# Two neighbouring groups' score maxima split, transposed, copied and stacked together

## The edit

From the second item on (group 8 of 32), two neighbouring groups form a unit. The maxima of both are gathered in one buffer, split by four GpSimd operations on twice the columns, transposed by two TensorE transposes into 32 rows instead of 16, copied by one ScalarE copy and moved by one DMA of twice the rows. The first item keeps one group a unit, so there are 20 units instead of 32. An exponential step of a paired group waits for the move of the whole unit. Nearly all numbers in PLACES are new (only those of a few kinds are shown here, where it speaks of places), and the DMAs of units 14 and 15 are started on ScalarE's queue.

```diff
--- before.py
+++ after.py
@@ -46,6 +46,7 @@
 MAX_TERM = TERMS - 1
 MAX_PARTS = 4
 MAX_ROWS = 4 * MAX_PARTS
+PAIRED_FROM = 8
 COLUMNS = 5 * LAYERS + 3
...
-ROWS_ON_SYNC = (4, 5, 6, 7, 8, 9, 10, 11, 12, 13, 14, 15, 16, 17, 18, 19, 24, 25, 26, 27, 28, 29, 30, 31)
+ROWS_ON_SYNC = (4, 5, 6, 7, 8, 9, 10, 11, 12, 13, 16, 17, 18, 19)
...
-    ('exp',): (9.08, 9.44, 11.92, 13.21, 14.06, 15.64, 15.98, 17.37, 17.88, 19.50, 20.54, 21.53, 22.71, 23.28, 23.36,
...
-        115.45, 116.40, 117.87, 118.64, 119.82, 120.69, 121.35, 122.45, 124.12, 124.35, 124.43, 125.78, 126.43, 127.35,
-        127.95, 128.88, 129.77, 130.74, 131.33, 132.90, 133.72, 134.23, 134.89, 135.80, 136.29, 137.28, 138.53, 139.55,
-        139.81, 148.12, 150.86, 154.34, 154.87, 155.58, 159.02),
...
+    ('split_max',): (-46.57, -41.38, -29.09, -24.68, -13.61, 6.53, 9.18, 31.05, 37.37, 44.29, 57.57, 63.05, 81.88,
+        88.17, 92.76, 98.09, 108.46, 144.95, 144.96, 159.88),
+    ('max_t',): (5.31, 9.60, 14.64, 18.86, 23.08, 28.09, 32.27, 33.83, 42.22, 49.66, 58.01, 65.68, 82.95, 91.78, 99.52,
+        106.76, 117.00, 124.22, 133.20, 143.80),
+    ('exp',): (8.53, 10.92, 12.89, 13.54, 14.99, 16.58, 17.21, 18.43, 19.40, 20.63, 22.03, 22.81, 23.52, 24.87, 25.52,
...
+        114.93, 115.96, 117.45, 118.59, 119.67, 120.87, 123.08, 123.52, 125.15, 125.33, 126.96, 127.51, 128.47, 129.52,
+        130.60, 132.15, 132.46, 133.92, 134.08, 134.37, 135.63, 136.37, 138.71, 141.71, 142.47, 143.32, 144.90, 147.21,
+        148.03, 151.46, 151.57, 153.15, 156.16, 156.69, 158.35, 163.29),
...
@@ -219,6 +218,16 @@
 
 
 VEC_BANK, VEC_BEFORE = vec_banks()
+
+
+def unit_of(n):
+
+    return n if n < PAIRED_FROM else PAIRED_FROM + (n - PAIRED_FROM) // 2
+
+
+def unit_groups(u):
+
+    return range(u, u + 1) if u < PAIRED_FROM else range(2 * u - PAIRED_FROM, 2 * u - PAIRED_FROM + 2)
 
 
 def finished(kind, u):
@@ -307,10 +316,11 @@
         qk_stack = [sb(f"qk_stack{i}", [P, 2, HEADS // 2, TOK], BF16) for i in range(2)]
         q_stack, k_stack = [[stack[:, side] for stack in qk_stack] for side in range(2)]
         v_sb = [sb(f"v_sb{i}", [P, R, VROW]) for i in range(2)]
-        neg_max = sb("neg_max", [P, 2, HR, 2, 2])
-        max_parts = sb("max_parts", [P, 2, HR, 2, MAX_PARTS, 2], BF16)
-        max_rest = sb("max_rest", [P, HR, 2, 2])
-        max_rows = sb("max_rows", [MAX_ROWS, 2, HT], BF16)
+        neg_max = sb("neg_max", [P, 2, HR, 2, 4])
+        single_parts = sb("single_parts", [P, 2, HR, 2, MAX_PARTS, 2], BF16)
+        max_parts = sb("max_parts", [P, 2, HR, 2, MAX_PARTS, 4], BF16)
+        max_rest = sb("max_rest", [P, HR, 2, 4])
+        max_rows = sb("max_rows", [2 * MAX_ROWS, 2, HT], BF16)
         probs = sb("probs", [P, PBUF, 2, 2, HT])
         o_sb = sb("o_sb", [P, 2, 2, HT])
         l_inv = sb("l_inv", [P, 2, HR, HEADS])
@@ -473,13 +483,18 @@
             eng.wait_ge(qk_split[h], 3 * (u // 2) + 2)
             eng.tensor_tensor(part(u, 2), rest[:, h], part(u, 1), ALU.subtract).then_inc(qk_split[h], 1)
 
+        def parts_of(u):
+
+            return (single_parts if len(unit_groups(u)) == 1 else max_parts)[:, u % 2]
+
         def rows_in(eng, u):
 
-            half, g = divmod(u, 4)
+            groups = unit_groups(u)
+            half, g = divmod(groups[0], 4)
             item, _, _, h = half_of(half)
             eng.wait_ge(act_read, ACT_READ["max_t", u] + 1)
-            eng.dma_start(q_stack[item % 2][MAX_TERM::2 * TERMS, 2 * g:2 * g + 2, HT * h:HT * h + HT],
-                          max_rows[:, u % 2, :]).then_inc(rows_loaded[u % 2], 16)
+            eng.dma_start(q_stack[item % 2][MAX_TERM::2 * TERMS, 2 * g:2 * g + 2 * len(groups), HT * h:HT * h + HT],
+                          max_rows[0:MAX_ROWS * len(groups), u % 2, :]).then_inc(rows_loaded[u % 2], 16)
 
         def in_normal(eng, u):
 
@@ -680,7 +695,7 @@
             def score_exp(e):
                 item, h, g, kc, n = e // 32, e // 16 % 2, e // 4 % 4, e % 4, e // 4
                 if kc == 0:
-                    pe.wait_ge(rows_loaded[n % 2], 16 * (n // 2 + 1))
+                    pe.wait_ge(rows_loaded[unit_of(n) % 2], 16 * (unit_of(n) // 2 + 1))
                 banks = [act_slot(("exp", e, s)) for s in range(2)]
                 for a in range(2):
                     for s in range(2):
@@ -742,8 +757,8 @@
                     pe.wait_ge(max_split, 4 * (u + 1))
                     bank = act_slot(job)[:, 0:HT // 2].bitcast(BF16)
                     for r in range(HR):
-                        mm = nc.tensor.transpose(bank[0:MAX_ROWS, r * P:(r + 1) * P],
-                                                 max_parts[:, u % 2, r].rearrange("p s n a -> p (s n a)"), ident_bf[:, :])
+                        mm = nc.tensor.transpose(bank[0:MAX_ROWS * len(unit_groups(u)), r * P:(r + 1) * P],
+                                                 parts_of(u)[:, r].rearrange("p s n a -> p (s n a)"), ident_bf[:, :])
                     mm.then_inc(act_filled, 1)
                 elif kind == "o_t":
 
@@ -851,7 +866,8 @@
                     if u >= 2:
                         act.wait_ge(rows_loaded[u % 2], 16 * (u // 2))
                     bank = act_bank[ACTQ[job] % ACT_RING][:, 0:HT // 2].bitcast(BF16)
-                    nc.scalar.copy(max_rows[:, u % 2, :], bank[0:MAX_ROWS, :]).then_inc(act_read, 1)
+                    nc.scalar.copy(max_rows[0:MAX_ROWS * len(unit_groups(u)), u % 2, :],
+                                   bank[0:MAX_ROWS * len(unit_groups(u)), :]).then_inc(act_read, 1)
                     if u not in ROWS_ON_SYNC:
                         rows_in(act, u)
                 elif kind == "clear":
@@ -943,8 +959,9 @@
                     dve.wait_ge(vec_filled, VEC[job] + 1)
                     bank = vec_bank[:, VEC_BANK[job], :]
                 if kind == "max":
-                    n, qt, a = u // 4, u // 2 % 2, u % 2
-                    if u % 4 == 0 and n >= 2:
+                    n, qt = unit_of(u // 4), u // 2 % 2
+                    a = 2 * (u // 4 - unit_groups(n)[0]) + u % 2
+                    if u == 4 * unit_groups(n)[0] and n >= 2:
                         dve.wait_ge(max_split, 4 * (n - 1))
                     if JOINED:
                         first = VEC_BANK[job]
@@ -1075,8 +1092,10 @@
             nc.gpsimd.memset(neg_half[:, :], -0.5).then_inc(pool_setup, 1)
             nc.gpsimd.memset(picker[:, :, :, :, :, :], 0.0).then_inc(picker_cleared, 1)
             for i in range(2):
+                nc.gpsimd.memset(single_parts[:, i, :, :, MAX_PARTS - 1, :], 0.0).then_inc(pool_setup, 1)
+            for i in range(2):
                 nc.gpsimd.memset(max_parts[:, i, :, :, MAX_PARTS - 1, :], 0.0).then_inc(pool_setup, 1)
-            pool.wait_ge(pool_setup, 3)
+            pool.wait_ge(pool_setup, 5)
 
             for job in JOBS:
                 kind, u = job[0], job[1] if len(job) > 1 else None
@@ -1145,19 +1164,20 @@
                         pool.wait_ge(bias_parts, 6)
                 elif kind == "split_max":
 
-                    n = 4 * u
-                    part, whole = max_parts[:, u % 2], neg_max[:, u % 2]
-                    pool.wait_ge(vec_read, (VEC["max", n + 3] if JOINED else VEC["max", n + 3, 1]) + 1)
+                    n, last = 4 * u, 4 * unit_groups(u)[-1] + 3
+                    width = 2 * len(unit_groups(u))
+                    part, whole, rest_of = parts_of(u), neg_max[:, u % 2, :, :, 0:width], max_rest[:, :, :, 0:width]
+                    pool.wait_ge(vec_read, (VEC["max", last] if JOINED else VEC["max", last, 1]) + 1)
                     if u >= 2:
                         pool.wait_ge(act_filled, ACTQ["max_t", u - 2] + 1)
                     nc.gpsimd.tensor_copy(part[:, :, :, 0, :], whole).then_inc(max_split, 1)
                     pool.wait_ge(max_split, n + 1)
-                    nc.gpsimd.tensor_tensor(max_rest[:, :, :, :], whole, part[:, :, :, 0, :], ALU.subtract)\
+                    nc.gpsimd.tensor_tensor(rest_of, whole, part[:, :, :, 0, :], ALU.subtract)\
                         .then_inc(max_split, 1)
                     pool.wait_ge(max_split, n + 2)
-                    nc.gpsimd.tensor_copy(part[:, :, :, 1, :], max_rest[:, :, :, :]).then_inc(max_split, 1)
+                    nc.gpsimd.tensor_copy(part[:, :, :, 1, :], rest_of).then_inc(max_split, 1)
                     pool.wait_ge(max_split, n + 3)
-                    nc.gpsimd.tensor_tensor(part[:, :, :, 2, :], max_rest[:, :, :, :], part[:, :, :, 1, :],
+                    nc.gpsimd.tensor_tensor(part[:, :, :, 2, :], rest_of, part[:, :, :, 1, :],
                                             ALU.subtract).then_inc(max_split, 1)
                 elif kind == "x_biased":
                     _, seq, layer, h = half_of(u)
```

More of the change, by code:

```diff
@@ L74 @@
     ('warm_up',): (-64.15, -29.82),
[L75 to L93, removed]
[9 rows of a table removed]
[L103 to L106, removed]
@@ L107 @@
```

(63 more changed lines are left out.)

## What the kernel has to compute

```python
def attention(x):                      # x: (16, 512, 128)
    q, k, v = split(x @ qkv_w + qkv_b) # to (16, 16 heads, 512, 8)
    q, k = apply_rotary(q), apply_rotary(k)
    scores = einsum('bhqd,bhkd->bhqk', q, k) * 8 ** -0.5
    return merge_heads(softmax(scores) @ v) @ out_w + out_b
def ffn(x):
    h = layernorm(x) * ln_gamma + ln_beta
    y = silu(h @ dequant(fc1_q, fc1_scales) + fc1_bias)
    return x + 0.5 * (y @ dequant(fc2_q, fc2_scales) + fc2_bias)
x = x + attention_a(layernorm(x)); x = x + ffn(layernorm(x))
x = x + attention_b(layernorm(x)); x = x + ffn(layernorm(x))
```

## Baseline

| | before |
|---|---|
| time, median of 3 runs | 263.4 us (263.07 to 263.74) |
| time of the profiled execution | 262.77 us |
| its span, slowest core (all: 258.2 to 261.0) | 261.0 us |
| TensorE (PE) busy | 233.0 us, 89% |
| VectorE (DVE) busy | 209.6 us, 80% |
| ScalarE (ACT) busy | 188.1 us, 72% |
| GpSimd (POOL) busy | 129.1 us, 49% |
| PE busy from 60 to 235 us | 95 to 97% of each stretch |
| PE wait for the exponentials on ACT (L688) | 8.0 us in 22 waits |
| granted TensorE clock, 29 to 60 us | 0.83; 1.00 in every other stretch |

### Its profile

One profiled execution on the slowest core, in us unless ns is written; L12 is line 12 of the kernel. 1 busy time (PEld: TensorE's weight loads), 2 busy tenths in 40 slices (PEclk: granted clock), 3 DMA queues, 4 the chain that ended last, 5 costly groups with the idle time before them and its releaser, 6 DMA issues.

```text
span 261.0 us, 6471 instructions; the slowest of 8 cores (258.2 to 261.0 us)
## 1 busy us (share of the span) xinstructions
PE 233.0 (89%) x2352; PEld 119.8 (46%) x2352; DVE 209.6 (80%) x323; ACT 188.1 (72%) x369; POOL 129.1 (49%) x278
## 2 busy tenths in 40 slices
PE   0999669999999999999999898898899999988986
PEld 0735312334435635654645473343343454533686
DVE  3599979979998988998388999999899869672253
ACT  1444457888887788788855868887878888988621
POOL 4103617884481188766851786382661114122952
PEclk9999975999999999999999999999999999999999
DMA  6536845456230000145520034544003000000001
GB/s 121 151 89 144 206 135 144 126 162 164 84 82 4 1 4 3 45 123 145 144 82 1 4 84 132 154 109 139 1 4 84 4 1 24 5 1 4 1 26 37
DMA packets 32231, 19.40 MB, mean 74 GB/s; under 512 B 1732, under 2 KB 31560, under 8 KB 32200
## 3 DMA queue, kind: packets, MB, share of 16 engines
q1 hardware_dynamic: 32008, 18.92, 27.0%
q10 hardware_dynamic: 192, 0.07, 0.1%
HBM read 11.05 MB, written 7.67 MB: 72 GB/s over the span
## 4 chain that ended last, share of the span: by engine, by line
PE 69%; ACT 9%; DMA 8%; DVE 6%; issue 5%; SPq 1%; ACTq 1%; POOL 0%; DVEq 0%
PE o_bank L707 23%; PE act_bank L688 15%; PE vec_bank L675 12%; ACT probs L848 6%; PE act_bank L823 5%; PE vec_bank L832 5%; DMA qk_stack<-max_rows 4%; PE act_bank L646 2%; DVE neg_max L951 2%; PE act_bank L818 2%; DMA x_all<-in_x 1%; PE act_bank L774 1%; PE vec_bank L774 1%; DMA qk_dram<-parts 1%; DMA qk_stack<-qk_dram 1%
## 5 line engine op out<-in xcount | busy, mean ns | idle before, releaser
L848 ACT ACTIVATE probs<-act_bank 128x512 f32<-128x512 f32 x256 | 139.0, 596 | 30.1 <-PE act_bank L688 20.8
L951 DVE TENSOR_REDUCE neg_max<-vec_bank 128x2 f32<-128x1024 f32 x128 | 151.3, 1216 | 9.2 <-PE vec_bank L675 8.7
L707 PE MATMUL o_bank<-probs,v_sb 128*32 128x256 f32 x1024 | 75.7, 390 | 0.0
L688 PE MATMUL act_bank<-qk_stack 64*128 64x256 bf16 x512 | 51.5, 277 | 10.5 <-ACT probs L848 8.0
L675 PE MATMUL vec_bank<-qk_stack 64*128 64x512 bf16 x256 | 50.8, 399 | 4.2 <-DMA qk_stack<-qk_dram 2.4
L1153 POOL CAST max_parts<-neg_max 128x8 bf16<-128x8 f32 x32 | 6.2, 195 | 67.3 <-DVE neg_max L951 67.2
L688 PEld LDWEIGHTS act_bank<-qk_stack 64*128 64x128 bf16 x512 | 19.4, 94 | 38.6 <-ACT probs L848 26.4
L707 PEld LDWEIGHTS o_bank<-probs,v_sb 128*32 128x32 f32 x1024 | 24.1, 108 | 23.6 <-issue 13.3
L675 PEld LDWEIGHTS vec_bank<-qk_stack 64*128 64x128 bf16 x256 | 12.6, 94 | 37.4 <-issue 20.8
L1000 DVE SCALAR_TENSOR_TENSOR act_sb<-fc_t,act_bank 128x512 f32<-128x512 f32 x16 | 10.9, 684 | 10.9 <-ACT fc_t L921 10.9
L823 PEld LDWEIGHTS act_bank<-hT,ints 128*128 128x128 f32 x128 | 16.8, 192 | 1.3 <-ACT hT L915 0.8
(11 more groups left out here) (100 smaller groups left out, 275.8 us busy)
## 6 DMA issues: line engine op xcount, KB each, us to landing
qk_stack<-qk_dram SPq DMA_DIRECT2D x10, 512.0 KB, 4.4
qk_dram<-parts SPq DMA_DIRECT2D x20, 192.0 KB, 2.3
qk_stack<-qk_dram SPq DMA_DIRECT2D x4, 384.0 KB, 4.2
qk_dram<-parts SPq DMA_DIRECT2D x12, 128.0 KB, 2.3
qk_dram<-parts SPq DMA_DIRECT2D x3, 288.0 KB, 4.3
rows_sb<-in_row_t SPq DMA_DIRECT2D x1, 704.0 KB
trig<-in_trig_t SPq DMA_DIRECT2D x2, 256.0 KB, 4.9
qk_stack<-qk_dram SPq DMA_DIRECT2D x2, 256.0 KB, 5.3
```

Source lines behind the costliest of these rows:

```text
L688: mm = nc.tensor.matmul(banks[s][:, a * HT:(a + 1) * HT], k_stack[item % 2][rows, 2 * g + a, kc * P:(kc + 1) * P], q_stack[item % 2][rows, ...
L707: mm = nc.tensor.matmul(o_bank[32 * j:32 * j + 32, HT * pair:HT * pair + HT], v_sb[item % 2][:, kc, col:col + VCOLS], probs[:, e % PBUF, s ...
L848: nc.scalar.activation(probs[:, u % PBUF, s].rearrange("p a n -> p (a n)"), act_bank[n % ACT_RING][:, :], ACT.Exp, scale=SCALE).then_inc(a ...
L951: nc.vector.tensor_reduce(neg_max[:, n % 2, qt, :, a], vec_bank[:, first:first + 2, :], AX_X, ALU.max, negate=True).then_inc(vec_read, 1)
```

## A guess before measuring

The prediction took TensorE as the limit, with ScalarE nearly level. Its terms, -2.2 - 0.6 + 1.5 = -1.3 us, led from 263.4 to 262.1 us, range 259.3 to 266.0 us.

## Measured

Slower: a run takes 0.53% more time than it did.

The changed kernel takes 264.87 us (median of 21 runs, 263.52 to 268.09), against 263.40 us for the kernel before in the same 21 rounds. The ratio is 1.0053, 95% interval 1.0036 to 1.0071: slower by half a per cent, about 1.4 us. (Runs in which one die ran at a far lower clock, and the changed kernel's one run of 268.09 us, are left out of every ratio here; this leaves one of the experiments with a single run.) The profiled execution took 263.69 us and its slowest core, 5, had a span of 261.6 us.

The account below looks back on a forecast made before the run.

Parts of the forecast that it names:

- The savings: 12 of 32 transpose jobs removed: 2.2 us on TensorE's chain of waits, plus 0.6 us for 12 ScalarE copies.
- The loss: After the last pass for maxima, 14 exponential steps stand where 9 did; five more leave TensorE idle about 1.5 us.
- The strongest way to slower: An item's first paired unit comes late, ScalarE catches up; two 2 us stalls, longer tail: about 266 us; slower 0.28.

## Looking back

### Why the prediction was wrong

The prediction was 262.1 us, faster by 1.3 us, from three terms: 2.8 us saved by twelve fewer transpose jobs and copies, and 1.5 us lost at the end of the kernel, because five more exponential steps stand behind the last pass for maxima. The kernel became slower by about 1.4 us, 264.9 us. The time lies in the range of 259.3 to 266.0 us; the direction was wrong.

**The main cause** is the new order at the border between the two layers, where its longer lag costs TensorE idle time. A core works on four items, its two sequences in the first layer and then the same two in the second, so the border lies between the second item and the third. A pair needs eight maxima and not four before its first exponential, and the new order runs the exponentials further behind the maxima. Across that border the maxima can't run ahead as far, since the second layer's queries need the first layer's result: the second item's last reduction of maxima came 8.1 us earlier than before (116.7 for 124.8 us), the third item's first one only 2.3 us (130.6 for 132.9 us). The longer lag is then paid on both sides: 13 exponential steps for 8 stand behind the second item's last pass for maxima, and 12 passes for maxima for 8 ahead of the third item's first exponential. From that item's first reduction to its first exponential took 16.5 us for 10.6 us, of which four more reductions of 1.22 us on VectorE are 4.9 us. With both sides put back to single groups and the old order, and six of the twelve savings kept, the kernel took 0.9978 of the kernel before (interval 0.9955 to 1.0001, so level with it or just faster), the changed kernel 1.0053. This is how the five kernels stand, idle time being the mean of eight cores in the profiled execution:

| end of item 2 | item 3 | ratio to before | first exponential of item 3, us | TensorE idle, 110 to 160 us | cores at low clock in 110 to 160 us |
|---|---|---|---|---|---|
| before | before (kernel before) | 1 | 143.5 | 2.9 | 0 |
| new | new (the change) | 1.0053 | 147.1 | 5.2 | 6 |
| new | before | 1.0059 | 143.0 | 5.1 | 4 |
| before | new | 1.0132 | 148.5 | 5.6 | 6 |
| before | before, pairs elsewhere | 0.9978 | 142.2 | 3.3 | 0 |

Neither side alone helps, both together do. The time goes with the idle time of that stretch, and not with the third item's first exponential alone. What is shown is that the new order at the border costs this. That pairs can't do with a shorter lag there is argued from their eight maxima and was not tested: no run had pairs at the border in the old order. With the changed kernel's order and every group single, the third item's first exponential came at 147.2 us as well.

The chain of waits in the changed kernel shows the first side at work (start us, us, what):

```profile
116.69 0.34 PE vec_bank L690 x2
117.03 0.02 issue
117.05 1.24 DVE neg_max L968
118.29 0.06 issue
118.34 0.71 POOL max_parts L1173
119.05 0.07 issue
119.12 0.23 POOL max_rest L1175
119.36 0.05 issue
119.41 0.21 POOL max_parts L1178
119.61 0.07 issue
119.69 0.23 POOL max_parts L1180
119.92 0.04 issue
119.96 0.30 PE act_bank L760 x2
120.26 0.02 issue
120.28 0.34 ACT max_rows L869
120.62 0.04 issue
120.66 0.61 ACT probs L863
121.27 0.14 issue
121.40 0.42 PE act_bank L703 x4
```

From the second item's last maxima pass (L690) the way to the next score pass (L703) goes through VectorE, four GpSimd operations, TensorE, ScalarE's copy and an exponential: 4.4 us in which the chain holds TensorE for 0.3 us. It did other work in between, but was idle for 0.8 us of these 4.4. The same chain further on shows the second side, ahead of the third item's first exponential; there TensorE was idle for 1.0 of the 4.3 us from 139.9 to 144.2 us:

```profile
139.52 0.34 PE vec_bank L690 x2
...
141.75 1.23 DVE neg_max L968
...
144.15 0.28 PE act_bank L760 x2
```

VectorE has almost nothing to do at 120 to 130 us, while afterwards, from 130 to 160 us, it is 91% busy (90% in the kernel before) and has the four more reductions ahead of the first exponential. One row of its timeline (start us, us, what; in brackets the idle time ahead of it and what ended it):

```profile
128.95 0.69 DVE L1017 SCALAR_TENSOR_TENSOR act_sb<-fc_t,act_bank 128x512 f32<-128x512 f32 x1 [5.64 <-ACT fc_t L937]
```

In the kernel before VectorE still had maxima of the second item to reduce in that stretch, and the same row has a wait of 2.1 us:

```profile
129.03 0.69 DVE L1000 SCALAR_TENSOR_TENSOR act_sb<-fc_t,act_bank 128x512 f32<-128x512 f32 x1 [2.10 <-ACT fc_t L921]
```

**The savings, put at 2.8 us.** Too small. With the changed kernel's order kept and all 32 jobs done one group at a time, the time rose from 1.0053 to 1.0209 of the kernel before: 4.1 us, 0.34 us a job in the mean (two runs; by the ends of both intervals 3.0 to 5.2 us; that kernel also had four buffers in turn for two), nearly all of it behind the third item's first exponential, where the two kernels were still level. The prediction counted a job's transposes at 0.09 to 0.21 us of the chain of waits and gave the copies 0.6 us in all. A job also stands between the score passes in the ring of three banks and in the lists of ScalarE and GpSimd, and this is not in the transposes' own time. How the 4.1 us divide was not measured. The Trainium skill, "TensorE: Matmul & The Clock Gate", Part 1, gives 55.6 ns from start to start for 128 columns at full clock; by that the 24 transposes would be an estimate of 24 x 55.6 ns = 1.3 us. The chain's rows of a job, two transposes in 0.09 and in 0.21 us, lie on both sides of its 0.11 us, and the run shows that this is a third of what a job is worth.

**The loss, put at 1.5 us at the end of the kernel.** This step failed: a lag was priced at one of the places where it is paid, and not the dearest. At the end it cost less than that: between the last reduction of maxima and the last exponential step TensorE was idle for 2.1 us where it was 1.5 us before (means of eight cores), 0.6 us more. From the first exponential of the last item to the last instruction took 61.7 us before and 60.9 us after (mean spans of 259.9 and 260.4 us, less that exponential's start at 198.2 and 199.5 us), so the savings of that item outweighed it. At the layer border, six jobs' savings given up brought the time down by 0.75% (2.0 us). Those savings are 6 x 0.34 = 2.1 us by the mean, or 2.7 us by what the kernel with single groups lost over the third item, so by this estimate the border cost 4 to 5 us. With 4.1 us saved and a net loss of 1.4 us, that leaves about 1 us on which no run bears; the new order of the other stretches is a guess only, and the seams of the mixed orders may carry some of it, too.

**The strongest way to slower** named in the prediction was close to what happened: the first paired unit of an item comes late, because its eight maxima must end before any exponential of the item, with ScalarE idle meanwhile. It put two stalls of 2 us and a longer tail at 266 us. The stall was one, 3.6 us at the third item. At the second item, whose first exponential came at 82.1 us against 82.7 us before, the maxima had run ahead and nothing was lost.

**The clock** was not in the prediction. In the kernel before TensorE had full granted clock from 60 to 258 us in every core. In the changed kernel six of eight cores fell to half for 3.4 us, two of them twice, between 121 and 154 us, behind stretches with more idle time, and the slowest core ran 84 matmuls in 10 us where 124 had run. Over 20 runs of the changed kernel, the 41 core spans with a mean granted clock under 0.970 average 262.0 us, the 32 from 0.984 up 259.8 us. As the metric is the slowest core, such stretches count even if few cores have them: with only the third item put back, four cores had them near 121 us and averaged 260.6 us in the profiled execution, the others 258.5 us. That is a connection within one kernel, not an experiment on the clock. Idle time of 110 to 160 us did not bring the low clock every time: in the changed kernel a core that was idle for 5.2 us kept full clock and one idle for 4.5 us fell twice. With the first pair of the third item split into single groups, the kernel took 1.0071 with 4.8 us idle and only two cores at low clock in that stretch. So a loss of this size came with only part of the low clock, though that kernel was also idle for 2.1 us more than the changed one from 160 to 210 us (5.2 for 3.1 us). This points to idle time as the larger part; how the loss divides stays open.

### What to carry to other kernels

Batching small jobs between two passes lengthens the distance that the first pass must lead, and this has a price wherever the lead must be built anew: look for each point at which the first pass can't run ahead, not only for the end. Batch inside the steady stretches and keep single units on both sides of such a point; here that gave 0.9978 of the time before where pairs throughout gave 1.0053. It undid the loss, and the gain over the kernel before is too small to be sure of (interval up to 1.0001). In a kernel in which every engine walks a fixed list, price an undo of two parts only with each part alone and both together measured: taking back the third item alone brought nothing (1.0059), the end of the second item alone made it worse (1.0132).

### What the runs showed of the hardware

- ScalarE's copy out of PSUM took 354 ns (mean) with 32 partitions and 352 ns with 16, and the transposes of 32 rows took the same 219 ns as those of 16. GpSimd's cast of twice the columns took 196 ns at the median (238 mean) against 191 ns.
- TensorE of the slowest core of the changed kernel had been busy 9.2 of the 10 us from 110 to 120 us, and fell to half clock at 122.8 us. From 110 to 150 us no single wait of it was over 0.8 us; of its list of waits, the first two (us in all, times, longest):

```profile
PE act_bank L703 <- ACT probs L863: 2.2, 4, 0.8
PE act_bank L760 <- POOL max_parts L1180: 0.6, 2, 0.3
```

- With every group single, twelve pairs of transposes placed about four passes ahead cost 11 us more than the same transposes at the later places and with four buffers in turn (1.062 against 1.0209 of the kernel before), partly through seven waits for GpSimd of 2.4 us at most, 5.7 us in all.
